# Expert-major routing weights, written-out gathers that read the index tile, and two weight splits on VectorE

### Which function is being tuned?

```python
h = byte_emb[x] + mean over n = 3..8 of ngram_emb[n][hash_n(x)] / n * sigmoid(gate[n])   # then @ W_enc.T + b_enc
h = h + taylor_attention(layernorm(h))             # 8 heads, second-order feature map, causal
x_flat = layernorm(h)                              # 2048 tokens
probs = softmax(x_flat @ Wr, axis=0)               # over the tokens, for each of 8 experts
vals, idx = top_k(probs.T, 1024)                   # each expert takes 1024 tokens
hid = gelu(einsum(x_flat[idx], W1) + b1)           # 128 -> 512
out_e = einsum(hid, W2) + b2                       # 512 -> 128
h = h + scatter_add(idx, vals * out_e)
```

### Which lines change?

The scratch tensor and the tile w_tok are stored expert-major, so that an expert's 2048 weights are one contiguous row; the first broadcast load (the last held expert, whose last step alone is weighed that way) takes the last quarter. The gathers are written out, not in a loop, and take their offsets from the index tile itself, without a copy; the first n-gram length is hashed as a group of its own, and four gathers of sequence 1 stand ahead of the rest of sequence 0's. Each gather of a half waits for the sums of that half. The hash sums read the integer windows. The two memsets of the accumulator go ahead of the gathers; the low parts of the first two experts' weights go from GpSimd to VectorE, after the first one-hot.

```diff
-HASH_GROUPS = (((0, 2), (12, 0)), ((2, NG), (38, 25, 12, 0)))
+HASH_GROUPS = (((0, 1), (0,)), ((1, 2), (12, 0)), ((2, NG), (38, 25, 12, 0)))
-        scratch = nc.dram_tensor("weights_scratch", (TILES, EXPERTS, P), F32, kind="Internal").ap()
+        scratch = nc.dram_tensor("weights_scratch", (EXPERTS, TILES * P), F32, kind="Internal").ap()
-        w_tok = sb("w_tok", [P, TILES, EXPERTS])
+        w_tok = sb("w_tok", [P, EXPERTS, TILES])
...
-            def load_token_weights(kind, e, par):
-                sp.dma_start(w_bc[:, kind, par, :].rearrange("p (t q) -> p t q", q=P),
-                             scratch[:, bass.ds(e, 1), :].rearrange("t a q -> t (a q)")
-                             .partition_broadcast(P)).then_inc(wbc_landed[kind][par], 16)
+            def load_token_weights(kind, e, par, first=0):
+                sp.dma_start(w_bc[:, kind, par, first:], scratch[e, first:].partition_broadcast(P))\
+                    .then_inc(wbc_landed[kind][par], 16)
...
-            load_token_weights(1, HELD - 1, 1)
+            load_token_weights(1, HELD - 1, 1, (CHUNKS - 1) * CHUNK)
...
-            def gather(n, par):
-                nc.gpsimd.tensor_copy(
-                    index_b[:, par, :].rearrange("p (a k) -> p a k", a=HALVES),
-                    index[:, bass.ds(n * HALVES, HALVES), :]).then_inc(s["index_copied"], 1)
-                pool.wait_ge(s["index_copied"], n)
...
+            middle = TILES * P // 2
+            nc.gpsimd.memset(acc[:, 0:middle], 0.0).then_inc(s["acc_ready"], 2)
+            nc.gpsimd.memset(acc[:, middle:], 0.0).then_inc(s["held_added"], 2)
+
+            def gather(n, a, k):
+                nc.gpsimd.indirect_dma_start(
+                    rows[:, n % 2, a * NG + k, :], None, table,
+                    bass.IndirectOffsetOnAxis(ap=index[:, n * HALVES + a, k:k + 1], axis=0))\
+                    .then_inc(rows_landed[n % 2][a], 16)
+            pool.wait_ge(s["index_ready"], 1)
+            gather(0, 0, 0)
+            gather(0, 1, 0)
+            pool.wait_ge(s["index_ready"], 2)
+            gather(0, 0, 1)
+            gather(0, 1, 1)
+            gather(1, 0, 0)
+            gather(1, 1, 0)
+            pool.wait_ge(s["index_ready"], 3)
...
+            for n in range(2, BATCH):
                 for a in range(HALVES):
+                    pool.wait_ge(sums_mm[a], n - 1)
                     for k in range(NG):
...
+                        gather(n, a, k)
...
-            for par in range(2):
-                low_weights(par, par)
-
-            middle = TILES * P // 2
-            nc.gpsimd.memset(acc[:, 0:middle], 0.0).then_inc(s["acc_ready"], 2)
-            nc.gpsimd.memset(acc[:, middle:], 0.0).then_inc(s["held_added"], 2)
...
-            V.tensor_copy(win[:], win_i[:]).then_inc(link.sem, 1)
-            dve.wait_ge(link.sem, link.next())
-            V.tensor_copy(hsum[:, 0, :], win[:, :, 0]).then_inc(link.sem, 1)
-            dve.wait_ge(link.sem, link.next())
...
+            def first_low_weights(e):
+
+                dve.wait_ge(s["whi_ready"], 2 * (e + 1))
+                V.tensor_tensor(w1_lo[:, e, :], w1_in[:, e, :], w1_hi[:, e, :].bitcast(F32), ALU.subtract)
+                V.tensor_tensor(w2_lo[:, e, :, :], w2_in[:, e, :, :], w2_hi[:, e, :, :].bitcast(F32),
+                                ALU.subtract).then_inc(s["w_split"], 1)
+
             def front_only():
                 onehots(0)
+                for e in range(2):
+                    first_low_weights(e)
                 front_norm(0)
...
-                V.tensor_tensor(w_tok[:], chosen[:], key[:], ALU.mult).then_inc(s["w_ready"], 1)
+                V.tensor_tensor(w_tok[:].rearrange("p e t -> p t e"), chosen[:], key[:], ALU.mult).then_inc(s["w_ready"], 1)
```

More of the change, by code:

```diff
@@ L63, in lm_layer @@
         win_i = sb("win_i", [P, TILES, WINDOW], I32)
-        win = sb("win", [P, TILES, WINDOW])
         gate = sb("gate", [P, NG])
@@ L88, in lm_layer @@
         index = sb("index", [P, TILES, NG], I32)
-        index_b = sb("index_b", [P, 2, HALVES * NG], I32)
         onehot = sb("onehot", [BYTES, SEQ])
@@ L228, in lm_layer @@
             "apart", "masks", "pool_chain", "dve_chain", "gate_exp", "diags", "table_mm",
-            "table_ready", "index_ready", "index_copied",
+            "table_ready", "index_ready",
             "onehot_ready", "h_mm", "front_chain", "stats_ready",
@@ L362, in _ @@
             sp.wait_ge(s["wt_ready"], 1)
-            sp.dma_start(scratch.rearrange("t e q -> (t e) q"), w_tr[:]).then_inc(s["w_stored"], 16)
+            sp.dma_start(scratch.rearrange("e (t q) -> (e t) q", q=P), w_tr[:]).then_inc(s["w_stored"], 16)
             sp.wait_ge(s["w_stored"], 16)
-            load_token_weights(1, HELD - 1, 1)
+            load_token_weights(1, HELD - 1, 1, (CHUNKS - 1) * CHUNK)
             load_token_weights(0, 0, 0)
@@ L415, in _ @@
                            allow_small_or_imprecise_dtypes=True).then_inc(s["masks"], 1)
-            def gather(n, par):
-                nc.gpsimd.tensor_copy(
-                    index_b[:, par, :].rearrange("p (a k) -> p a k", a=HALVES),
-                    index[:, bass.ds(n * HALVES, HALVES), :]).then_inc(s["index_copied"], 1)
-                pool.wait_ge(s["index_copied"], n)
-                pool.sem_inc(s["apart"], 1)
+            middle = TILES * P // 2
+            nc.gpsimd.memset(acc[:, 0:middle], 0.0).then_inc(s["acc_ready"], 2)
@@ L423, in gather @@
+            gather(0, 0, 1)
[3 more added lines that the diff above has]
+            pool.wait_ge(s["index_ready"], 3)
+            for a in range(HALVES):
+                for k in range(2, NG):
+                    gather(0, a, k)
+            for a in range(HALVES):
+                for k in range(1, NG):
+                    gather(1, a, k)
+            for n in range(2, BATCH):
                 for a in range(HALVES):
+                    pool.wait_ge(sums_mm[a], n - 1)
@@ L424, in gather @@
                     for k in range(NG):
[L425 to L439, removed]
@@ L440, in _ @@
-            gather(1, 1)
-            with pool.Fori(1, BATCH // 2) as i:
-                for par in range(2):
-                    pool.wait_ge(sums_mm[1], 2 * i + par - 1)
-                    gather(2 * i + par, par)
+                        gather(n, a, k)
             def low_weights(e, par):
@@ L706, in _ @@
                 for j in range(summed + 1, NGRAMS[end - 1]):
-                    V.scalar_tensor_tensor(out=hsum[:, j, :], in0=win[:, :, j], scalar=256.0 ** j,
-                                           in1=hsum[:, j - 1, :], op0=ALU.mult, op1=ALU.add)\
+                    before_j = win_i[:, :, 0] if j == 1 else hsum[:, j - 1, :]
+                    V.scalar_tensor_tensor(out=hsum[:, j, :], in0=win_i[:, :, j], scalar=256.0 ** j,
+                                           in1=before_j, op0=ALU.mult, op1=ALU.add)\
                         .then_inc(link.sem, 1)
@@ L1333, in routing @@
                     pe.wait_ge(s["w_ready"], 1)
-                    nc.tensor.transpose(ps_wt, w_tok[:].rearrange("p t e -> p (t e)"), ident[:])\
+                    nc.tensor.transpose(ps_wt, w_tok[:].rearrange("p e t -> p (e t)"), ident[:])\
                         .then_inc(s["wt_mm"], 1)
```

### Where does the old version spend its time?

One profiled execution on the slowest core, in us unless ns is written; L12 is line 12 of the kernel. 1 busy time (PEld: TensorE's weight loads), 2 busy tenths in 40 slices (PEclk: granted clock), 3 DMA queues, 4 the chain that ended last, 5 costly groups with the idle time before them and its releaser, 6 DMA issues.

```text
span 398.4 us, 5859 instructions
## 1 busy us (share of the span) xinstructions
PE 325.0 (82%) x1790; PEld 250.7 (63%) x1790; DVE 249.9 (63%) x597; ACT 228.9 (57%) x443; POOL 227.9 (57%) x248
## 2 busy tenths in 40 slices
PE   1166888979989688778899799799639999399995
PEld 0155667767767555535577577578428888288884
DVE  6803435675685958643888988742147777279883
ACT  1211454546656336678778586578507887377870
POOL 6777777777777910041776867569026556038471
PEclk9999898998999869996999999899959999789999
DMA  5511222112121310000000101006767634755203
GB/s 135 142 46 49 52 52 54 48 42 53 46 53 46 86 54 3 2 0 0 2 0 1 55 0 53 2 7 68 117 123 107 132 88 100 110 121 109 36 0 105
DMA packets 31784, 22.88 MB, mean 57 GB/s; under 512 B 2897, under 2 KB 29010, under 8 KB 31698
## 3 DMA queue, kind: packets, MB, share of 16 engines
q1 hardware_dynamic: 28690, 16.32, 20.7%
q0 software_dynamic: 3072, 6.30, 6.2%
HBM read 21.49 MB, written 1.11 MB: 57 GB/s over the span
## 4 chain that ended last, share of the span: by engine, by line
PE 33%; POOL 21%; DVE 13%; issue 13%; DMA 12%; ACT 7%; SPq 0%; POOLq 0%; DVEq 0%; ACTq 0%
POOL arena L426 17%; DMA w_bc<-weights_scratch 10%; PE psum L1221 9%; PE psum L1222 8%; PE psum L1223 8%; POOL arena L436 3%; DVE cnt L940 2%; ACT psum L645 2%; ACT hid_hi L638 2%; DVE ge L933 2%; DVE hid_lo L890 1%; DVE arena L817 1%; PE psum L1146 1%; ACT hid L645 1%; PE psum L1178 1%
## 5 line engine op out<-in xcount | busy, mean ns | idle before, releaser
L426 POOL DMA_INDIRECT arena<-in_table,index_b x84 | 81.7, 972 | 29.2 <-issue 23.5
L890 DVE TENSOR_TENSOR hid_lo<-psum,hid_hi 128x512 fp32r<-128x512 f32 x96 | 63.0, 685 | 39.6 <-ACT psum L645 39.6
L645 ACT ACTIVATE psum<-psum,b_e 128x512 f32<-128x512 f32 x96 | 63.0, 669 | 17.1 <-PE psum L1223 17.1
L1221 PE MATMUL psum<-x_hi,w_hi 128*128 128x512 f32 x128 | 53.3, 417 | 18.3 <-DVE hid_lo L890 17.1
L638 ACT ACTIVATE hid_hi<-psum,b_e 128x512 fp32r<-128x512 f32 x80 | 55.7, 696 | 19.7 <-PE psum L1223 19.4
L1221 PE MATMUL psum<-hid_hi,w_hi 128*128 128x512 f32 x128 | 53.1, 414 | 0.0
L1222 PE MATMUL psum<-hid_hi,w_lo 128*128 128x512 f32 x128 | 51.9, 405 | 0.0
L1223 PE MATMUL psum<-x_lo,w_hi 128*128 128x512 f32 x128 | 51.7, 404 | 0.0
L1222 PE MATMUL psum<-x_hi,w_lo 128*128 128x512 f32 x128 | 51.7, 404 | 0.0
L1223 PE MATMUL psum<-hid_lo,w_hi 128*128 128x512 f32 x128 | 51.3, 401 | 0.0
L1100 PE MATMUL psum<-arena 128*128 128x128 f32 x192 | 31.7, 328 | 22.2 <-DMA arena<-in_table,index_b 11.4
(11 more groups left out here) (176 smaller groups left out, 611.1 us busy)
## 6 DMA issues: line engine op xcount, KB each, us to landing
w_bc<-weights_scratch SPq DMA_DIRECT2D x9, 1024.0 KB, 24.9
w_in<-in_w SPq DMA_DIRECT2D x18, 256.0 KB, 3.2
arena<-in_table,index_b POOLq DMA_INDIRECT x84, 2.5
out<-w_bc SPq DMA_DIRECT2D x4, 256.0 KB, 2.3
w_bc<-in_x_flat SPq DMA_DIRECT2D x1, 512.0 KB, 5.6
arena<-in_table,index POOLq DMA_INDIRECT x12
win_i<-in_windows SPq DMA_DIRECT2D x1, 64.0 KB, 1.8
encb<-in_enc_byte_t SPq DMA_DIRECT2D x1, 64.0 KB
```

What stands on the lines that cost most here:

```text
L426: nc.gpsimd.indirect_dma_start(rows[:, par, c, :], None, table, bass.IndirectOffsetOnAxis(ap=index_b[:, par, c:c + 1], axis=0))\
L645: nc.scalar.activation(g, ps_hid[f], ACT.Gelu, bias=bias).then_inc(gelu_ready[f], 1)
L890: V.tensor_tensor(hid_lo[:, c % 2, f, :], ps_hid[f], hid_hi[:, c % 2, f, :].bitcast(F32), ALU.subtract)\
L1221: mm(o, wh, xh, start=first, stop=False)
```

### How long did it take before?

| quantity | value |
|---|---|
| median of 3 runs | 401.03 us |
| profiled execution: its time / its span | 400.16 us / 398.4 us |
| TensorE busy (matmul) | 325.0 us, 82% of the span |
| VectorE, ScalarE, GpSimd busy | 249.9, 228.9, 227.9 us |
| mean granted TensorE clock | 0.94 of full speed |
| DMA | 22.88 MB in 31784 packets, 29010 of them under 2 KB |

### What did the forecast say?

The prediction took GpSimd's gathers to bound the kernel up to sequence 6's sums, and TensorE's waits for broadcast weights to cost 16.3 us behind the routing search. Savings 4.6 + 6.3 + 15 = 25.9 us gave 375.0 us, range 367 to 388.

### Did it help?

The kernel now needs 6.7% less time.

| | before | after |
|---|---|---|
| median of 4 runs each | 401.32 us (399.98 to 402.12) | 374.28 us (371.95 to 377.44) |
| ratio | | 0.9335, 95% interval 0.9257 to 0.9412 |
| profiled execution: time / span | 400.16 / 398.4 us | 375.24 / 373.5 us |
| TensorE busy; mean granted clock | 325.0 us; 0.94 | 313.3 us; 0.97 |

The account below looks back on a forecast made before the run.

Parts of the forecast that it names:

- The sum: Whole kernel: gathers 4.6, operation on xn 6.3 and broadcast waits 15 make 25.9 us saved, so 375 us.
- the front: Before the routing search: gathers without index copies 4.6 us, VectorE's freed operation on xn about 6.3 us, added.
- the second half: Behind the routing search: weights landing sooner end most of TensorE's 16.3 us in two waits, say 15 us.
- The shortened first load: First broadcast load behind the routing search: a quarter of the size, counted within the 15 us.
- index copies: GpSimd's gathers: seven copies each stretch a step by 0.77 us; six on the chain, 4.6 us saved.
- VectorE's held operation on xn: At 133.90: 6.99 us instead of 0.60 until GpSimd's subtractions and memsets end; moving them returns about 6.3 us.
- The memsets: Before the first gather: accumulator memsets, 0.95 us each, against one hash scale fewer; left to cancel.
- The rival: Broadcast loads: all partitions reading the same 8 KB at half rate, waits grow some 30 us, near 420 us; slower 0.04.

Follow-up runs that it names:

- the front's changes alone: The changed kernel with the old token-major scratch, w_tok and whole broadcast loads put back: 394.35 us, ratio 0.9842 against the kernel before.

### Why was the prediction right, and which of its terms were mis-sized?

The main cause of the outcome is the layout of the routing weights in DRAM. With that alone put into the kernel before, the time fell from 401.20 to 379.49 us, and the stretch from the store of the weights to the end from 131.1 to 110.9 us; in the changed kernel it is 111.0. Token-major, an expert's 2048 weights lie in 16 pieces of 512 bytes, and the broadcast to 128 partitions is 2048 pieces; expert-major it is 128 rows of 8 KB. The count of DMA packets fell by 17280, just what this makes for the nine loads (9 x 2048 pieces less 9 x 128 rows; those of the short load are 2 KB). The lines of the load itself (in the views of the tile, ns: least, median, most on SyncE's DMA queue) show the price, before and after:

```profile
L348 SPq DMA_DIRECT2D w_bc<-weights_scratch x9: 377/7254/11622, 268.8 to 350.1; - x9
```

```profile
L346 SPq DMA_DIRECT2D w_bc<-weights_scratch x9: 319/430/503, 264.0 to 325.6; - x9
```

A load occupied the queue for 7.25 us before and for 0.43 us after, and landed after 24.9 and 8.6 us. Which held the old loads back, the queue that issues them or the DMA engines, no run separates. The Trainium skill, "DMA: Bandwidth & Descriptors", section "Why a DMA increments its semaphore by 16 and not by 1", says that one descriptor moves one contiguous run of the last dimension; the packet counts agree. The Trainium skill, "DMA: Bandwidth & Descriptors", section "Specifications", gives 512 bytes as the least transfer for line rate; the pieces had just that size, and the loads landed after three times as long as with 8 KB rows, which speaks against counting on it: the measurement decides.

Point by point:

- **The sum.** Forecast 25.9 us and 375 us; measured 27.0 us between the medians, 24.9 between the profiled spans. The terms were less right than the total: the front came short, the second half gave more, and the errors nearly cancel.
- **The second half, forecast 15 us.** The mechanism was right, the size too small: 20.1 us. Waiting for the broadcast weights ended whole (of 19.5 us on VectorE and 16.3 on TensorE nothing is left with the layout alone). The forecast left out what the waits did to TensorE's clock: behind the first, TensorE ran 4.8 us at 0.50 of full speed (1.2 GHz), behind the second 6 us at 0.64; without them the clock is 1.00 over the whole stretch, and the same 473 matmuls take 106.05 us instead of 109.97. The shortened first load, named as a part of this, adds nothing to be seen once rows are 8 KB (110.9 us to the end without it, 111.0 with it); alone on the old layout it was worth 11.5 us.
- **The front, forecast as 4.6 us for the gathers' index copies and 6.3 us for VectorE's held operation on xn, added.** This step failed. The search starts 6.2 us sooner, and with the front's changes alone the kernel was 6.9 us faster, not 10.9. The two savings lie on branches that meet: VectorE's held operation (6.99 us before, 0.60 after) and the last gathered rows. Before, TensorE had these rows only at 135.74 us, while the operation had been held since 133.90; of the hold only 2.76 us were left as a wait of TensorE's. With the hold gone, the rows set the start of the step, at 134.58 us, and only 3.9 us came back there. In the changed kernel's trace TensorE then worked on them for 3.3 us at clock 0.51; with the front's changes alone it did so in 1.8 us at 1.00, and 5.3 us came back. Another 2.1 came in the step that follows, 13.4 us at clock 0.99 in the changed kernel against 15.5 at 0.85 before.
- **The index copies, 0.77 us each.** The pauses went, seven times 0.77 or 5.4 us, but the 96 gathers together took 97.3 us instead of 93.4, and the first started 0.27 us later, so the last ended only 1.2 us sooner. Of these 3.9 us 2.1 are the price of the change itself: a gather of 2.51 us instead of 0.94 lies under the four subtractions that VectorE now runs, and with these back on GpSimd the gathers took 95.2 us. The rest are gathers of 1.2 to 1.8 us under unbroken runs of VectorE's operations, as one of 1.64 us at 117.11 us; why they meet more of those than before stays open. The copy as such is not what cost 0.77 us: put back ahead of each sequence's gathers, it took 0.17 us.
- **The memsets, now ahead of the first gather, against a shorter hash before its index: left to cancel.** Right in size (the first gather moved by 0.27 us), by a mechanism not foreseen: the memsets held VectorE's hash for 1.8 us. With them behind the gathers again the first gather started 1.8 us sooner.
- **The rival, 420 us**, that all partitions reading the same 8 KB would be slow: nothing of it is to be seen. The quarter load landed after 4.7 us and a whole one after 8.6. The rival's 22 us for 1 MB was below the 24.9 us of before, so the 30 us that it added have no row behind them.

The 1.5 us lost in the routing search are one of its steps, which ran at clock 0.83 for 10 us in the changed kernel and at 1.00 in the kernel before. Of the traces of these two kernels and of six variants, that of the changed kernel and that of its front with the old layout show it (76.9 and 76.8 us for the stage); the other six take 75.3 to 75.5 us, two of them with the weight splits on VectorE as in the changed kernel. TensorE waits 2.3 us in that step in both kernels; why the clock fell in one only stays open.

### What carries over to other kernels?

Look at the shape of a DMA's contiguous runs before its bytes: a scratch tensor written once and read back many times should be laid out for the reads. When two savings are found on one stage, ask whether they lie one behind the other or on branches that meet; the second kind gives only what the slower branch allows. A wait that ends on TensorE's path is worth more than its own length where the clock falls during it, so read the granted clock of the stretch behind it too.

### What did the runs show of the hardware?

- VectorE and GpSimd held each other up, and for longer than one instruction. An operation of VectorE on two elements a partition took 4.20 us, until the fourth of GpSimd's weight subtractions was over; the pair on xn in the kernel before took 6.99 us, until four subtractions and two memsets were; a memset, which reads no tensor, held it as well (1.99 and 1.57 us against 0.18). The Trainium skill, "SBUF — State Buffer", section "Who interferes with whom", says that the two engines share one pair of ports and that the second to come is blocked until the first is done with its instruction. The trace agrees with the block; that it lasted over a whole run of GpSimd's instructions, not one, is what these runs add.
- The hold works the other way too: a gather took 2.51 us in the kernel after (3.66 in the kernel with the index copies back) while VectorE ran four subtractions with two SBUF inputs each, and 0.94 where GpSimd itself ran them behind the last gather.
- With 8 KB rows the DMA engines moved 193 GB/s at a busy share of 0.50 (the 20.7 us behind the store in the kernel after); with 512-byte pieces 100 GB/s at 0.66 (the 26.9 us behind it in the kernel before). Per busy time that is 2.5 times as much.
